# Conv-attention hybrid on 8 cores: one block of softmax sums in every step, and the next batch's projections on odd steps

### What is the reference?

```python
qkv = jnp.einsum('oc,bchw->bohw', pw_w, x)                      # 3 projections of 128 channels
q, k, v = jnp.split(qkv.reshape(b, 4, 96, h, w), 3, axis=2)
attn = jnp.einsum('bnchw,bncyx->bnhwyx', q, k) * (1.0 / np.sqrt(32))
attn = jax.nn.softmax(attn, axis=-1)                            # over x, 32 keys
out = jnp.einsum('bnhwyx,bncyx->bnchw', attn, v)
x = jnp.einsum('oc,bchw->bohw', out_w, out) + out_b + input
```

### Which lines change?

Before, the first block of a group's sums was held back one step and made with the second (none at `t` % 4 = 1, two at `t` % 4 = 2). After, each step makes one block. Before, batch 1 was projected in steps -8 to -3, and each later batch in steps 3, 4, 5, 7, 8 and 11 of the batch before it (q0, q1, k0, k1, v0, v1). After, every batch but the first is projected in steps 1, 3, 5, 9, 11 and 13 of the batch before it (k0, q0, k1, q1, v1, v0); batch 1 thus in steps 1 to 13. The wait for the bf16 halves is split: the first half of a batch's queries waits for q0, k0 and k1, the second for q1.

```diff
 KINDS = [(kind, th) for kind in "qkv" for th in range(2)]
+LIGHT = {1: ("k", 0), 3: ("q", 0), 5: ("k", 1), 9: ("q", 1), 11: ("v", 1), 13: ("v", 0)}
 PREPARED = {}
 for _b in range(1, B):
-    for (_kind, _th), _at in zip(KINDS, range(START, START + len(KINDS)) if _b == 1 else (3, 4, 5, 7, 8, 11)):
+    for _at, (_kind, _th) in LIGHT.items():
         PREPARED[STEPS * SUB * (_b - 1) + _at] = (_b, _kind, _th)
...
-        def bf16_made(eng, b):
-
+        def bf16_made(eng, b, th):
+
+            needed = [("q", 0), ("k", 0), ("k", 1)] if th == 0 else [("q", 1)]
             for these, s in ((BY_SCALAR, b_half_act), (BY_VECTOR, b_half_dve)):
-                n = [j for j in these if PREPS[j][1] != "v" and PREPS[j][0] <= b]
+                casts = [PREPS[j] for j in these if PREPS[j][1] != "v"]
+                n = [i + 1 for i, (of, kind, at) in enumerate(casts) if of == b and (kind, at) in needed]
                 if n:
-                    eng.wait_ge(s, len(n))
+                    eng.wait_ge(s, max(n))
...
-                if at == 0 and half_of_keys == 0:
-                    bf16_made(pe, b)
+                if at % HALF == 0 and half_of_keys == 0:
+                    bf16_made(pe, b, at // HALF)
...
-                if 0 <= t - L_SUM < NPAIR and (t - L_SUM) % SUB:
-
-                    if (t - L_SUM) % SUB == 1:
-                        sums0(t - L_SUM - 1)
+                if 0 <= t - L_SUM < NPAIR:
                     sums0(t - L_SUM)
                 if t in PREPARED:
                     prepare(PREPS.index(PREPARED[t]))
```

### Where does the old version spend its time?

How to read it: one execution, slowest core, us unless ns; L and a number is a source line. 1 busy time by engine, 2 the same in 40 slices (tenths; PEclk the granted TensorE clock), 3 DMA queues, 4 the chain that set the end, 5 groups by cost and what they waited for, 6 DMA issues and landing times. The chain is left out here.

```text
span 1041.6 us, 26418 instructions; the slowest of 8 cores (1037.3 to 1041.6 us)
## 1 busy us (share of the span) xinstructions
PE 958.8 (92%) x11115; PEld 447.7 (43%) x11115; DVE 757.4 (73%) x1337; ACT 837.7 (80%) x912; POOL 110.5 (11%) x138
## 2 busy tenths in 40 slices
PE   5789999999999999999999987986999999999998
PEld 3345445455454444454555442653333333333343
DVE  2559989989899889899899563846455555547835
ACT  4688888888888878888888554657999999999672
POOL 2000000000000000000000003687002103031200
PEclk9589999999999999999999999987999999999999
DMA  6001011111101010111011100367542222221101
GB/s 184 1 22 42 22 26 38 28 37 33 30 22 42 21 42 22 35 29 42 22 42 22 42 22 1 89 215 246 151 109 80 73 70 73 75 68 51 27 1 41
DMA packets 57921, 58.34 MB, mean 56 GB/s; under 512 B 17326, under 2 KB 52468, under 8 KB 57804
## 3 DMA queue, kind: packets, MB, share of 16 engines
q1 hardware_dynamic: 53168, 44.74, 17.0%
q0 software_dynamic: 4624, 11.92, 3.3%
q10 hardware_dynamic: 12, 0.00, 0.0%
HBM read 22.55 MB, written 17.29 MB: 38 GB/s over the span
## 5 line engine op out<-in xcount | busy, mean ns | idle before, releaser
L1450 DVE TENSOR_TENSOR arena<-arena 128x1024 f32<-128x1024 f32 x256 | 301.2, 1222 | 25.6 <-ACT arena L829 25.5
L902 ACT ACTIVATE arena<-ps 128x1024 f32<-128x1024 f32 x256 | 252.3, 1030 | 34.9 <-PE ps L1118 32.4
L938 ACT ACTIVATE arena<-ps 128x1536 f32<-128x1536 f32 x192 | 258.7, 1657 | 2.5 <-PE ps L1283 2.5
L1501 DVE TENSOR_TENSOR arena<-ps,arena 128x1024 bf16<-128x1024 f32 x128 | 156.7, 1224 | 56.9 <-PE ps L1088 44.9
L1598 DVE TENSOR_TENSOR arena<-arena,mask 128x128 f32<-128x128 f32 x512 | 115.8, 289 | 112.1 <-ACT arena L938 112.0
L1303 PE MATMUL ps<-arena 128*9 128x512 f32 (+7 forms) x2048 | 161.2, 411 | 0.6 <-DVE arena L1598 0.6
L875 ACT ACTIVATE arena<-ps 128x1024 bf16<-128x1024 f32 x128 | 131.5, 1029 | 35.0 <-PE ps L1088 32.9
L1153 PE MATMUL ps<-arena 128*32 128x256 f32 x2048 | 137.8, 383 | 7.9 <-DVE arena L1450 5.2
L1118 PE MATMUL ps<-arena 32*128 32x256 f32 x2048 | 142.6, 380 | 0.0
L1283 PE MATMUL ps<-Yall,arena 51*128 51x512 bf16 (+7 forms) x1024 | 119.5, 293 | 13.5 <-ACT arena L938 9.6
L1134 PE MATMUL ps<-arena,same 128*32 128x256 f32 x2048 | 131.5, 386 | 0.0
(11 more groups left out here) (193 smaller groups left out, 798.6 us busy)
## 6 DMA issues: line engine op xcount, KB each, us to landing
arena<-arena SPq DMA_DIRECT2D x128, 128.0 KB, 2.7
arena<-kst SPq DMA_DIRECT2D x128, 96.0 KB, 2.3
kst<-arena POOLq DMA_DIRECT2D x7, 768.0 KB, 4.6
X<-in_x SPq DMA_DIRECT2D x8, 512.0 KB, 9.9
kst<-arena POOLq DMA_DIRECT2D x7, 512.0 KB, 5.8
attn<-arena SPq DMA_DIRECT2D x120, 18.0 KB
kst<-arena POOLq DMA_DIRECT2D x7, 256.0 KB, 5.9
qst<-arena SPq DMA_DIRECT2D x12, 128.0 KB, 2.5
```

The lines of the kernel that those rows point to most:

```text
L902: act.activation(slots[:, 2 * duo:2 * duo + 2], pair("scores", 2 * t + duo).rearrange("p (n s q) -> p n s q", n=2, s=2), ACT.Exp, scale=SC ...
L938: act.activation(ring[:, u % 4, c * BPC * HALF:(c + 1) * BPC * HALF], bank(BPC * ((f + 1) % 2), BPC), ACT.Exp).then_inc(d_exp, 1)
L1450: dve.tensor_tensor(e, e, spread_r[g % 2].rearrange("p n q -> p (n q)"), ALU.mult).then_inc(b_norm, 1)
L1501: dve.tensor_tensor(v, pair("second", u), v, ALU.max).then_inc(b_both, 1)
```

### How fast was the old version?

| | before |
|---|---|
| median of 3 runs | 1043.69 us (1043.65 to 1104.58) |
| profiled execution | span 1041.6 us on its slowest core (cores: 1037.3 to 1041.6) |
| TensorE busy, whole span | 958.8 us (92%) |
| ScalarE busy | 837.7 us (80%) |
| VectorE busy | 757.4 us (73%) |
| one 75 us stretch of this layer (220 to 295 us) | TensorE 70.95, VectorE 69.07, ScalarE 62.90 us busy |
| 26 to 45 us (raw products alone) | TensorE 14.41, VectorE 11.29, ScalarE 13.09 of 19 us; granted clock 0.59 |

### What was predicted before the run?

TensorE, VectorE and ScalarE were taken as all nearly full, with which one ends a step changing with its contents. The terms summed as 1043.7 - 15 - 8.5 + 6 - 1 = 1025 us, range 1015 to 1034.

### What happened to the run time?

New time over old: 0.9839, so faster.

The changed kernel takes 1028.35 us (1027.86 to 1029.64, 4 runs) against 1043.67 us before (4 runs beside it): a ratio of 0.9839, 95% interval 0.9804 to 0.9875, 15.3 us less. Medians are over all runs, and the ratios leave out clearly longer ones, like one of the four before at 1104.58 us, in which some cores are as a rule granted a lower clock. The profiled execution has a span of 1026.1 us on its slowest core (cores: 1023.0 to 1026.1).

What follows compares the result with a forecast made beforehand.

Steps and rivals of the forecast that it cites:

- the new places of the projections: Steady batches: projections at steps 1, 3, 5, 9, 11, 13 save 2.5 us per batch, -15 us over six batches.
- the even sums: TensorE's steps: one block of sums each fills the thin step and relieves the thick one, perhaps -1 us over the layer.
- What a group costs by its number of projections: Groups of four steps: first projection costs 0.7 us, second 1.3, third 1.9; two, one, two, one takes 68.3 us a batch.
- A free step between two projections: Groups of two projections: with a projection-free step between them, 17.4 us was taken, as an estimate, in place of 18.04.
- The logarithm: ScalarE, before first sums: 0.38 us, over before TensorE finishes scores; strongest way to slower, 0.8 us in 32 groups, +26.
- Batch 1, projected in batch 0 and no longer ahead of step 0: Lead-in and batch 0: -8.5 us ahead of step 0, +6 us back in steps 1 to 13 of batch 0.

### Why the time was near the forecast and its main reason wrong

The forecast of 1025 us (range 1015 to 1034, 0.36 for over 2% faster, 0.60 for within 2%) holds the measured 1028.35. That is in part luck. The forecast gave 15 us to the new places of the projections and 1 us to the even sums, one block of softmax sums in every step. The two together brought 14.0 us in the stretch that those terms are about (steps 19 to 115, core 5), but each alone brought next to nothing, and the split was wrong.

**The main cause.** The layer's steady batches went from 70.8 to 68.95 us because the even sums save time, and the new places (steps 1, 3, 5, 9, 11 and 13 in place of 3, 4, 5, 7, 8 and 11) keep that saving from being lost in a wait. With the new places but the old sums a batch takes 70.77 us and the kernel 1042.08; with even sums but the old places the kernel takes 1045.64, no gain; with both 1028.35. One block of sums in every step takes a wait of TensorE away: with the new places and the old sums (none in the first step of a group, two in the next) it stood idle 22.7 us ahead of projections on core 5, in the step that had no sums, and had two blocks to make in the next.

What ate this gain in the old places is a chain of transfers. The logarithms are spread over the partitions by four transfers issued one after another by SyncE, and ScalarE takes the exponential of what they bring. In steps that have a logarithm but no projection ScalarE gets there about 4.95 us after the logarithm, which is when the fourth transfer lands if nothing delays it. With even sums alone ScalarE waited 10.1 to 14.8 us by core, against 6.2 to 9.7 before. In step 1 it came 0.2 us sooner than before the change (5.05 against 5.28 us), but not in steps 9 and 13, where most of the waits are (4.95 against 4.65). What changed was that the last transfer landed over 5.4 us after the logarithm in 92 of 192 groups (24 on each of 8 cores), against 34 of 192 before the change. The new places put a projection into every step that has a logarithm, between it and that exponential. As long as there is a batch to project, the two then lie 6.1 to 6.3 us apart. In 42 of 192 groups the last transfer was as late as that after the change too, but at most 0.2 us of wait is left on any core. With even sums alone and half of the transfers left out, the wait went down to between 1.2 and 1.5 us and the kernel took 1034.48 us, against 1045.64 with all four: the even sums' gain was there all the time.

| projections | sums | transfers | groups of four steps, us | a batch, us |
|---|---|---|---|---|
| old places | old | 4 | 19.91, 18.04, 16.73, 16.10 | 70.78 |
| new places | old | 4 | 18.43, 17.00, 18.33, 17.00 | 70.77 |
| old places | even | 2 | 19.30, 17.75, 16.44, 15.78 | 69.27 |
| new places | even | 4 | 17.97, 16.66, 17.67, 16.65 | 68.95 |
| steps 1, 3, 4, 9, 11, 12 | even | 2 | 17.81, 16.65, 17.67, 16.64 | 68.76 |

The figures are the distances of the guard copies (an instruction of ScalarE that comes once in four steps) on core 5, in batches in which no late transfer stretched a group.

**What a group costs by its number of projections: wrong.** The forecast read off the groups of before that the first projection in four steps costs 0.7 us, the second 1.3 and the third 1.9, and that two, one, two, one would save 2.5 us a batch with even sums worth 1 us in the whole layer. With the old sums the rearranged groups saved nothing (18.43, 17.00, 18.33 and 17.00 us), so the prices of before were not prices by number alone: a step without sums and the doubled one behind it were in them. With even sums in the old places and half of the transfers the prices are near those read off, 0.7, 1.3 and 1.6 us (15.78, 16.44, 17.75, 19.30), but at them two, one, two, one would take 2 x 17.75 + 2 x 16.44 = 68.4 us, 0.9 less than the old places, and the new places took 68.95, only 0.3 less than 69.27.

**A free step between two projections, taken as worth 0.6 us in a group of two: wrong.** With the second projection in the very next step and two transfers instead of four, groups of two took 17.81 and 17.67 us, those of the whole change 17.97 and 17.67. With all four transfers that placing took 1044.76 us; its groups of two were 17.81 us where the transfer was in time and up to 19.2 us where it was not. What counts is whether a projection stands in the step of the logarithm.

**Even sums, taken at 1 us: mis-sized.** They are worth 1.8 us a batch in the new places (70.77 to 68.95) and 1.5 in the old ones with the transfer out of the way (70.78 to 69.27), 9 to 11 us over the six batches, of the 14.0 us that the change gained between steps 19 and 115 on core 5. There 11.0 (6 x 1.83) are the undisturbed length of a batch, 2.1 are groups of the kernel before that late transfers had stretched, and 1.0 is mostly the last group, which has no projection after the change either (15.33 us).

**The logarithm: right where the forecast looked.** It said that TensorE would not wait for it before the first block of sums, and the sums wait 1.0 us in all. It did not follow the logarithm on to the transfers, whose wait was in the trace before, at 7.6 us in 14 places.

**Batch 1, projected in batch 0 and no longer ahead of step 0: right.** Forecast were 8.5 us less ahead of step 0 and 6 more in batch 0. The guard copies on core 5 show 7.9 less at step -1 and 4.7 of it given back by step 19. With batch 1 back in its old place the kernel took 1030.87 us, 2.5 us above the whole change, as the two terms had it. With the old sums it would not have held: that kernel, with all projections in the new places, reached step 19 at 126.17 us, 2.0 us later than before.

**The transfers.** Their time can be added up: a logarithm takes 0.38 us, each transfer takes SyncE 0.59 us (median) to issue and lands 2.7 us (median) after the start of its issue, so the fourth lands about 0.38 + 3 x 0.59 + 2.7 = 4.9 us behind the logarithm's start, an estimate. With two transfers and no projection in the step, ScalarE came to the exponential after 4.93 us (478.60 to 483.53 us) and did not wait. Where it waited with four transfers, they ended at 6.04 us in one trace and 6.22 in another (480.07 to 486.29).

The traces show two ways in which the chain gets over a microsecond late. Either SyncE takes 1.2 to 2.1 us over one issue, and the rest follow later, or the fourth transfer takes 3.3 to 4.7 us to land. With even sums alone, 15 of the 63 waits over 0.6 us were of the first kind and 48 of the second. Both go with traffic of another queue. The wait at 486.29 us (steps 1, 3, 4, 9, 11 and 12, four transfers, core 5, from 480 to 487 us):

```profile
L607 SPq DMA_DIRECT2D arena<-arena x4: 543/589/712, 480.5 to 482.3; - x4
...
DMA to landing us min/median/max: 2.6/2.8/3.9
...
q8 instruction: 1, 0.02, 1.4%
```

The last line is one 16 KB packet of the queue that the profile calls instruction. In the six kernels with four transfers, the last transfer landed over 5.4 us after the logarithm in 306 of 1,152 groups, and in every one such a packet was in flight while the transfers were. In the 448 groups without one, it never landed later than 5.4 us; in 398 a packet did no such harm. This is a coincidence in time, read from the traces: no run moved these packets, and why they met the transfers more often with even sums alone is open.

The Trainium skill, "DMA: Bandwidth & Descriptors", section "Anatomy of one DMA — SWDGE (gpsimd) path", puts a transfer at about 2.0 us fixed plus its bytes over 436 GB/s, most of the fixed part being the confirmation of the write; for 128 KB that is an estimate of 2.3 us, on another issuing path. The trace's 2.7 us agrees roughly, and it decides.

### What carries over to other kernels?

A group of steps' price by what it holds is only good as long as nothing else in it moves: read it again with the second half of the change in mind, since two parts that are each worth next to nothing may be worth 15 us together. Follow every chain that runs through a transfer and back, and compare the time that the user leaves it with its latest landings and not with the median (here 4.95 us with up to 7.0): work that has to be done somewhere is best put between issue and use. A small wait that comes back in the same steps of the trace before (about 0.3 us in steps 9 and 13 of each batch, up to 1.5 us in a few, 7.6 us in 14 places) is the sign that such a chain has no slack left.

### Not expected of the hardware

The transfers that spread the logarithms (128 KB each, SBUF to SBUF, SyncE's queue) land after 2.7 us in the median, but 3.6 to 4.7 us at worst, by core and kernel, and a single issue takes SyncE up to 2.1 us in place of 0.59. Whenever the fourth landed over 5.4 us after the logarithm, a packet of the instruction queue had been in flight beside the transfers. The scatter differs by core: with even sums alone the cores ended between 1037.4 and 1047.1 us within one execution, and the kernel's time is that of the last. With the broadcast covered by a projection they ended between 1023.0 and 1026.1 us.
